# Attention probabilities turned by VectorE in 32x32 blocks, context by 32x32 products, fp32 scores of two heads at once

### Which function is being tuned?

```python
emb = silu(sin_emb(timestep)) @ W_ada + b_ada            # scale, shift
x = ln(src) * (1 + scale) + shift                         # [1024, 512]
q, k, v = (x @ W + b as 16 heads of 32)                   # per batch
scores = q / sqrt(32) @ k^T + attention_bias              # bias [16, 1024, 1024] fp32
scores = where(src_mask, -inf, scores)
probs = softmax(scores)
x = x + (probs @ v) @ Wo + bo
h = ln(x) * g2 + beta2
x = x + gelu2(h @ W1 + b1) @ W2 + b2                      # 512 -> 2048 -> 512
out = rotate(x, theta, phi)                               # pairs of columns
```

### What does the change do?

The step becomes a slot of two heads. The scores of a slot are four fp32 products with a contraction of 32, each in its own quarter of the array's rows; nothing is split or sent through DRAM for them. The exponentials of a row are turned by one VectorE instruction, each 32x32 block by itself, from SBUF to SBUF, which leaves keys on 32 partitions and the query blocks on the four partition quarters. The values are turned in the same way, written to DRAM and read back four times, so that each partition quarter holds them all. The context of a whole group is then made in a burst of 32x32 products, 16 of them per block of 32 keys, in the first slots of the next group (the last group in two bursts behind the last slot). The row sums' inverse is made once for a group. GpSimd takes over the low parts of the weights that VectorE made. Slot k+1's scores wait until both rows of slot k have left PSUM.

```diff
 def scores(k):
+    a, t, j = step_of(2 * k)
+    wait_if(pe, max_done, 2 * k)
     for half in range(2):
-        pe.matmul(out, qst[a % 2][:, j, t * P:(t + 1) * P], kst[a % 2][:, j, cols], start=True, stop=True)
+        for head in range(2):
+            rows = slice((2 * half + head) * DH, (2 * half + head + 1) * DH)
+            mm = pe.matmul(ps_s[head][:, half * CH:(half + 1) * CH], qpair[a % 2][rows, j // 2, t * P:(t + 1) * P],
+                           kpair[a % 2][rows, j // 2, :], start=True, stop=True)
-def turn(s):            # TensorE
-    for half in range(2):
-        for m in range(NK // 2):
-            tr = pe.transpose(ps_pT[half][:, m * P:(m + 1) * P], row[s % RING][:, kt * P:(kt + 1) * P], ident[:])
-def copy_out(eng, do, s, half):      # ScalarE 80 times, VectorE 48 times
-    do(probT[un % 2][:, j, half * (NK // 2):(half + 1) * (NK // 2), :], ps_pT[half][:].rearrange("p (m q) -> p m q", q=P))
+def turn(s):            # VectorE
+    a, t, j = step_of(s)
+    dve.wait_ge(exp_done, s + 1)
+    dve.transpose(pT[:, ROW_OF[a][t], j, :], row[s % RING][:]).then_inc(pT_done, 1)
-def context(w, tiles):
-    for kt in tiles:
-        for j in range(GH):
-            mm = pe.matmul(ps_ctx[j * DH:(j + 1) * DH, 0:P], vst[:, kt, cols], probT[w % 2][:, j, kt, :], ...)
+def burst(n, lo, hi):                # slots 1, 2, 3 of the next group: blocks 0-12, 12-24, 24-32
+    for b in range(lo, hi):
+        for j in range(GH):
+            for quad in range(GH):
+                out = ps_b[j * DH:(j + 1) * DH, quad, cols] if n < NG else bank[quad][j * DH:(j + 1) * DH, 0:DH]
+                mm = pe.matmul(out, vrep[quad * DH:(quad + 1) * DH, j, b, :],
+                               turned(a, tiles, j, b, quad), start=(b == 0), stop=(b == NB - 1))
-def store_parts(n), stack(n): q and k parts to DRAM and back, 12 times
+def store_v(a): sp.dma_start(vscr[a]..., vturn[...])
+def load_v(a):
+    for quad in range(GH):
+        sp.dma_start(vrep[quad * DH:(quad + 1) * DH]..., vscr[a]...)
 # TensorE, main loop
+for k in range(SLOTS):
+    a, i = divmod(k, GSLOTS)
+    if a and i == 0:
+        turn_rb(a - 1)
+    if a and i in BURST_AT:
+        burst(a - 1, *BURST_AT[i])
+    for _ in range(MM_AT.get(k, 0)):     # 12 in slots 0 to 6, 15 in slots 4 to 7 of groups 1 and 2
+        project(n, m, m + 1)
+    if k + 1 < SLOTS:
+        scores(k + 1)
+burst(NG - 1, 0, NB)                     # last group, first three tiles
+burst(NG, 0, NB)                         # its last tile
 # VectorE, main loop
+for k in range(SLOTS):
+    softmax_in(2 * k)
+    softmax_in(2 * k + 1)
+    if k:
+        turn(2 * k - 2)
+        turn(2 * k - 1)
```

More of the change, by code:

```diff
@@ L82, in wait_if, with step_of, proj_ends @@
         eng.wait_ge(sem, value)
+def step_of(s):
+    un, j = divmod(s, GH)
+    a, i = divmod(un, NT)
+    return a, ORDER[a][i], j
+def proj_ends():
+    ends, done = {}, 0
+    for k in range(SLOTS):
+        for _ in range(MM_AT.get(k, 0)):
+            done += 1
+            if done % PROJ_MM == 0:
+                ends.setdefault(k, []).append(len(START_PROJ) + done // PROJ_MM - 1)
+    return ends
 class Memory:
@@ L135, in build_program @@
     at_xT, at_xF = mem.room(16 * KB), mem.room(16 * KB)
[L136 to L142, removed]
+    at_kq = [mem.room(8 * KB) for _ in range(2)]
@@ L145, in build_program @@
+    at_wraw, at_wpart = mem.room(4 * KB), mem.room(12 * KB)
+    at_vrep, at_row_ring = mem.room(16 * KB), mem.room(RING * 4 * KB)
+    at_maskneg, at_cn, at_rb = mem.room(8 * KB), mem.room(8 * KB), mem.room(4 * KB)
+    at_pT = mem.room(ROWS * 16 * KB)
     xT = [[put(at_xT + p * 8 * KB, f"xT{p}", [P, KT, CH], F32R) for p in range(2)],
           [put(at_xF + p * 8 * KB, f"xF{p}", [P, KT, CH], F32R) for p in range(2)]]
-    kst = [put(at_kst[r], f"kst{r}", [KR, GH, S], F32R) for r in range(2)]
@@ L148, in build_program @@
[L148 to L156, removed]
@@ L157, in build_program @@
-    vst = put(at_v, "vst", [P, NK, D])
+    kpair = [put(at, f"kpair{r}", [P, GH // 2, CH]) for r, at in enumerate(at_kq)]
+    qpair = [put(at + 4 * KB, f"qpair{r}", [P, GH // 2, OWN]) for r, at in enumerate(at_kq)]
+    w_of = [[put(at_wpart + (2 * m + p) * 2 * KB, f"wqkv{m}_{p}", [P, KT, P], F32R) for p in range(2)] for m in range(3)]
+    raw_of = [put(at_wraw + m * 2 * KB, f"wqkv_raw{m}", [P, KT, P]) for m in range(2)]
+    vrep = put(at_vrep, "vrep", [P, GH, NB, DH])
+    vscr = [nc.dram_tensor(f"vscr{a}", [GH, DH, NB * DH], F32, kind="Internal").ap() for a in range(NG)]
@@ L166, in build_program @@
[L166 to L173, removed]
@@ L185, in build_program @@
-    w_part = [[put(a + p * 4 * KB, f"w_part{r}_{p}", [P, 2, D], F32R) for p in range(2)]
[L186 to L190, removed]
+    vfull = put(at_cn + 6 * KB, "vfull", [P, CH])
@@ new lines, in build_program @@
+    vturn = [put(at_cn + 2 * KB, "vturn", [P, NC, CH]), put(at_wpart, "vturn_last", [P, NC, CH])]
+    rb, rbT = put(at_rb, "rb", [P, NT, P]), put(at_rb + 2 * KB, "rbT", [P, NT, P])
+    pT = put(at_pT, "pT", [P, ROWS, GH, S])
+    silu = put(at_pT, "silu", [P, KT, ADA_W])
+    xfull = [put(at_pT + (4 + 2 * r) * KB, f"xfull{r}", [P, CH]) for r in range(2)]
+    ada_row = put(at_pT + 8 * KB, "ada_row", [P, 2 * P])
+    xin = [put(at_pT + (16 + 8 * c) * KB, f"xin{c}", [P, NK // 2, D]) for c in range(2)]
@@ new lines, in build_program @@
+    ada = put(at_pT + 32 * KB, "ada", [P, KT, 2 * D])
+    mask8 = put(at_pT + 64 * KB, "mask8", [P, NT, S], U8)
+    wo_raw = put(at_kq[0], "wo_raw", [P, KT, D])
+    wo = [put(at_xF + p * 8 * KB, f"wo{p}", [P, KT, D], F32R) for p in range(2)]
+    bo, b2 = put(at_wraw, "bo", [P, D]), put(at_wraw + 2 * KB, "b2", [P, D])
+    cT = [[put(at_kq[1] + (2 * r + p) * 2 * KB, f"cT{r}_{p}", [P, KT, P], F32R) for p in range(2)] for r in range(2)]
+    x2 = put(at_row_ring, "x2", [P, NT, D])
+    out_sb = put(at_row_ring + 8 * KB, "out_sb", [P, NT, D])
@@ new lines, in build_program @@
+    at_row0, at_row1, at_row2, at_row3, at_row4 = (at_pT + r * 16 * KB for r in range(ROWS))
+    hT = [put(at_row2 + p * 8 * KB, f"hT{p}", [P, KT, OWN], F32R) for p in range(2)]
+    u = [[put(at_row1 + (2 * r + p) * 2 * KB, f"u{r}_{p}", [P, OWN], F32R) for p in range(2)] for r in range(NU)]
+    sig = [put(at_row4 + (4 + 2 * r) * KB, f"sig{r}", [P, OWN]) for r in range(2)]
+    uf = [put(at_row4 + (8 + 2 * r) * KB, f"uf{r}", [P, OWN]) for r in range(2)]
+    hn, hfull = put(at_row4 + 12 * KB, "hn", [P, D]), put(at_row4 + 14 * KB, "hfull", [P, KT, P])
@@ L193, in build_program @@
+    w_raw = [put(a, f"w_raw{r}", [P, 2, D]) for r, a in enumerate((at_wpart + 4 * KB, at_wpart + 8 * KB, at_wpart, at_row4))]
+    w_part = [[put(a + p * 4 * KB, f"w_part{r}_{p}", [P, 2, D], F32R) for p in range(2)]
+              for r, a in enumerate((at_row0, at_row0 + 8 * KB, at_row3, at_row3 + 8 * KB))]
     ps_s = [nc.alloc_psum_tensor(f"ps_s{r}", [P, S], F32) for r in range(2)]
-    ps_pT = [nc.alloc_psum_tensor(f"ps_pT{r}", [P, CH], F32) for r in range(2)]
-    ps_x, ps_ctx = (nc.alloc_psum_tensor(n, [P, CH], F32) for n in ("ps_x", "ps_ctx"))
@@ L269, in freed @@
[L269 to L278, removed]
-        return [divmod(n, GH * NT) for n in range(count(max(s - 1, 0)), count(max(s, 0)))]
-    def proj_at(q, first):
-        i, at = divmod(q - first, PROJ_STEPS)
-        return i if at == 0 and 0 <= i < PROJ else None
-    def steps_of_unit(s, offset):
-        w = s // GH - offset
-        return w if 0 <= w < UNITS else None
@@ L302, in build_program @@
-    LAST_C_AT = STEPS + 7
+    ENDS = proj_ends()
+    PARTS = [(a, range(NT)) for a in range(NG - 1)] + [(NG - 1, range(NT - 1)), (NG - 1, range(NT - 1, NT))]
+    LATE = GSLOTS * (NG - 1)
+    SPLIT_WO_AT = {LATE + 2 + i: i for i in range(KT)}
     AHEAD = WRING - LAG + 1
@@ L305, in build_program, with negmax_at, sums_at, turned @@
     EARLY_U, EARLY_T = 2, 2
+    def negmax_at(s):
+        a, t, j = step_of(s)
+        return negmax[:, (a * NT + t) * GH + j:(a * NT + t) * GH + j + 1]
+    def sums_at(s):
+        a, t, j = step_of(s)
+        return rowsum[:, a % 2, t * GH + j:t * GH + j + 1]
+    def turned(a, tiles, j, b, quad):
+        parts, cols = slice(quad * DH, (quad + 1) * DH), slice(b * DH, (b + 1) * DH)
+        rows = [ROW_OF[a][t] for t in tiles]
+        if rows == list(range(rows[0], rows[0] + len(rows))):
+            return pT[parts, rows[0]:rows[0] + len(rows), j, cols]
+        assert rows == [0, 1, 3, 4]
+        two = pT[parts, 0:2, j, cols]
+        across, (step, n), inner = two.ap
+        return bass.AP(tensor=two.tensor, offset=two.offset, ap=[list(across), [3 * step, 2], [step, n], list(inner)])
     block = nc.Block()
@@ L384, in _ @@
[L384 removed]
             load_bias(0)
[L386 to L411 removed]
+            load_bias(1)
@@ new lines, in _ @@
+            load_wqkv(2)
+            for s in range(2, RING):
+                load_bias(s)
+            load_wqkv(3)
```

(245 more changed lines are left out.)

663 lines of the change are left out of this document (196 added, 467 removed).

### What does the profiler show before the change?

The page is one execution under the profiler, slowest core; times in us unless marked ns, Lnnn a source line. Parts: engine busy times, 40 slices in busy tenths (PEclk is TensorE's granted clock), DMA queues, the critical chain, the costliest instruction groups (busy, mean ns, idle before and its releaser), DMA issues.

```text
span 410.8 us, 6793 instructions; the slowest of 8 cores (399.5 to 410.8 us)
## 1 busy us (share of the span) xinstructions
PE 353.1 (86%) x2571; PEld 278.5 (68%) x2571; DVE 276.6 (67%) x481; ACT 210.3 (51%) x364; POOL 154.8 (38%) x82
## 2 busy tenths in 40 slices
PE   7697764999596899998989978677999999999992
PEld 7455553887374567776667766555779988888882
DVE  4597622288362968958779769899588456666447
ACT  3355601276362456765647757566685454554330
POOL 0055304704736645748754669476013000000000
PEclk9899895788766778888878889889899999999998
DMA  6993659347679565977587698992051033321002
GB/s 167 318 261 112 195 152 268 117 127 186 213 229 281 165 210 182 294 188 269 178 250 202 197 308 291 189 345 87 2 155 52 2 102 86 102 84 38 0 0 102
DMA packets 35823, 68.87 MB, mean 168 GB/s; under 512 B 2768, under 2 KB 15568, under 8 KB 35408
## 3 DMA queue, kind: packets, MB, share of 16 engines
q1 hardware_dynamic: 35792, 68.45, 55.3%
HBM read 61.10 MB, written 7.34 MB: 167 GB/s over the span
## 4 chain that ended last, share of the span: by engine, by line
PE 53%; DMA 22%; DVE 9%; issue 7%; SPq 5%; POOL 3%; ACT 2%; DVEq 0%; ACTq 0%
PE ps_s L670 11%; PE ps_pT L516 9%; DMA scr<-qk_part 8%; PE ps_s L507 6%; PE ps_ctx L537 5%; DMA row<-in_bias 5%; PE ps_pT L661 5%; PE ps_x L470 4%; DMA wv_raw<-in_Wv 3%; DMA kst<-scr 3%; DVE row L857 3%; PE ps_x L661 3%; POOL row L452 3%; DMA scr<-early_part 2%; PE ps_ctx L661 2%
## 5 line engine op out<-in xcount | busy, mean ns | idle before, releaser
L452 POOL TENSOR_TENSOR row<-row,maskneg 128x1024 f32<-128x1024 f32 x64 | 138.7, 2189 | 110.6 <-DMA row<-in_bias 110.6
L1114 ACT ACTIVATE row<-row,negmax 128x1024 f32<-128x1024 f32 x64 | 73.8, 1153 | 51.6 <-DVE negmax L857 51.5
L857 DVE CUSTOM_DVE_ANT_0 row<-ps_s,row 128x1024 f32<-128x1024 f32 x64 | 77.6, 1214 | 11.5 <-PE ps_s L507 10.0
L516 PE MATMUL ps_pT<-ident,row 128*128 128x128 f32 x512 | 79.9, 308 | 5.5 <-DVE probT L697 5.5
L516 PEld LDWEIGHTS ps_pT<-ident,row 128*128 128x128 f32 x512 | 70.9, 159 | 16.6 <-DVE probT L697 6.1
L507 PE MATMUL ps_s<-kst,qst 96*128 96x512 f32 x128 | 51.1, 487 | 33.3 <-DVE negmax L857 17.2
L697 ACT COPY probT<-ps_pT 128x512 f32<-128x512 f32 x80 | 45.6, 585 | 49.5 <-PE ps_pT L516 49.3
L507 PEld LDWEIGHTS ps_s<-kst,qst 96*128 96x128 f32 x128 | 25.0, 225 | 46.4 <-DVE negmax L857 22.9
L697 DVE COPY probT<-ps_pT 128x512 f32<-128x512 f32 x48 | 33.0, 688 | 27.0 <-PE ps_pT L516 26.7
L670 PE MATMUL ps_s<-w_part,u 128*128 128x512 f32 x192 | 45.9, 390 | 0.1
L537 PE MATMUL ps_ctx<-probT,vst 128*32 128x128 f32 x1024 | 45.5, 312 | 0.4 <-issue 0.4
(11 more groups left out here) (148 smaller groups left out, 441.3 us busy)
## 6 DMA issues: line engine op xcount, KB each, us to landing
row<-in_bias SPq DMA_DIRECT2D x64, 512.0 KB, 9.1
w_raw<-in_W SPq DMA_DIRECT2D x32, 256.0 KB, 3.2
scr<-qk_part SPq DMA_DIRECT2D x22, 256.0 KB
kst<-scr SPq DMA_DIRECT2D x8, 512.0 KB, 6.1
ada<-in_W_ada SPq DMA_DIRECT2D x4, 512.0 KB, 9.9
qst<-scr SPq DMA_DIRECT2D x4, 512.0 KB, 5.4
kst<-scr SPq DMA_DIRECT2D x8, 256.0 KB, 6.9
xin<-in_x SPq DMA_DIRECT2D x2, 512.0 KB, 6.3
```

What stands on the lines that cost most here:

```text
L452: pool.tensor_tensor(row[s % RING][:], row[s % RING][:], maskneg[:, (s // GH) % NT, :], ALU.add).then_inc(mask_added, 1)
L516: tr = pe.transpose(ps_pT[half][:, m * P:(m + 1) * P], row[s % RING][:, kt * P:(kt + 1) * P], ident[:])
L857: dve.tensor_tensor_reduce(row[s % RING][:], ps_s[s % 2][:], row[s % RING][:], -1.0, 3.0e38, ALU.add, ALU.min, negmax[:, s:s + 1]).then_in ...
L1114: act.activation(row[s % RING][:], row[s % RING][:], ACT.Exp, scale=-1.0, bias=negmax[:, s:s + 1], accum_out=rowsum[:, un % 2, j:j + 1]).t ...
```

### How fast was the old version?

| | |
|---|---|
| time, median of 3 runs | 413.29 us (412.93 to 413.86) |
| span of the profiled execution, slowest core (core 6) | 410.8 us |
| spans of all cores | 399.5 to 410.8 us |
| TensorE busy | 353.1 us (86%), 2571 matmuls |
| VectorE busy | 276.6 us (67%) |
| ScalarE busy | 210.3 us (51%) |
| GpSimd busy | 154.8 us (38%) |
| HBM read, written | 61.10 MB, 7.34 MB |

### Faster or slower?

The kernel now needs 20.6% more time.

The changed kernel takes 498.6 us (494.9 to 500.0, 4 runs) where the kernel before takes 413.1 us: 1.206 times as long, 95% interval 1.199 to 1.213. The profiled execution of the slowest core (core 7) spans 496.2 us.

What follows compares the result with a forecast made beforehand. VectorE was to set the pace: scores from 48 us, 32 slots 160 us, bursts 12 us, loads 5 us, last slot ending at 225 us; last context near 247 us, then 105 and 8 us: 360 us, range 342 to 390 us.

Steps and rivals of the forecast that it cites:

- Start of the scores at 48 us: Start of the kernel: without q and k going through DRAM, first scores start at about 48 us instead of 67.6 us.
- VectorE sets the slot, 5.0 us, a transposition at 1.2 us: Main loop: softmax input with readout 1.3 us, block transposition 1.2 us; a two-row slot 5.0 us, 32 slots 160 us.
- The forecast's strongest way to a slower kernel: Block transposition on VectorE: beside a busy GpSimd each takes 2.4 us, a slot 7.4 us, the kernel about 426 us.
- A burst of 192 is 5.2 us: Context bursts in the loop: 192 products issued every 27 ns take 5.2 us, with scores over 6 us.
- nine burst slots add 12 us: Slots holding context bursts: nine of them together lengthen the loop by some 12 us.
- The last two bursts, 14 us each, half of the first hidden: Behind the last slot, ending at 225 us: two bursts of 14 us, the first half overlapped; last context ends near 247 us.
- Bias rows and values, 5 us: DMA queues in the loop: bias rows and replicated values load close to what the queues carry, adding 5 us.
- Behind the last context, 105 us and 8 us more: Kernel's tail: the earlier kernel's 105 us stay, and three output projections that now come late add 8 us.

### Why was the prediction wrong?

The change lets VectorE turn the probabilities in 32x32 blocks and makes the context from 32x32 products. The forecast was 360 us, faster by 13%; measured was 498.6 us, slower by 21%. The main cause is the instruction supply of TensorE. The context of 32x32 products is 5120 matmul records (matmul instructions in the trace) with as many weight loads, where the context of before was 1024. TensorE takes 256 such instructions in 1.7 us and gets them in 3.45 to 4.0 us with the queues otherwise silent, and in up to 9.2 us beside bias and value transfers. With the same products made of half the instructions the kernel took 426.8 us, with half of the products left out 428.0 us, and with a quarter of the columns in the same number of instructions 498.3 us, as long as the changed kernel. The clock is out too: the same 128 records took 1.69 us at a granted clock of 1.00 and 2.39 us at 0.50, and the period was 3.45 us both times.

- **Start of the scores at 48 us, without q and k going through DRAM.** Right: 46.7 us, 21 us earlier than before.
- **VectorE sets the slot, 5.0 us, a transposition at 1.2 us.** Right outside the bursts and the waits for bias rows: 1.22 us measured, slots 4.6 us apart. The forecast's strongest way to a slower kernel, transpositions held up beside GpSimd to 2.4 us, did not come about; none shows idle time or a longer mean. The kernel got slower by another way.
- **"A burst of 192 is 5.2 us", nine burst slots add 12 us.** This step failed: the price of a context product was half of what it is. It took the 27 ns between 64 context records of before, from 304.1 to 305.8 us, as the price of a product. In the trace a record is half of an fp32 product: it counts 1024 of them where the code issues 512, and 5120 where it issues 2560. So 192 products are 384 records, 10.4 us at that price. The first burst of group 1 took from 103.95 to 117.9 us, 13.9 us in place of 5.2. Group 1's three bursts took some 31 us without the scores among them, 31 ns a record. So 27 ns for a record was nearly right, and that was luck: the 64 records of before ran without a pause, while here 128 records run in 1.69 us, 13 ns each, and a wait for instructions brings them to 27 ns. Between group 1's first scores that stand ahead of a burst (101.66 us) and the first behind the last (139.52 us) lie 38 us for three slots, in place of 19.
- **The last two bursts, 14 us each, half of the first hidden.** Same step. The last context ended at 371 us, 61 us behind the last scores, where the forecast had 22 us behind the last slot. At 27 ns for each of 2048 records the two bursts come to 55 us, and they took 57 us (from 313.8 us): the count alone doubles the term. The first of them began only 3.4 us behind the last scores, when the replicated values had come.
- **Bias rows and values, 5 us.** Too small. Reading the values back once took 17.9 us off. With nearly all of the context left out, the slots still took 189 us in place of 165 (160 of slots and these 5), and the chain of waits had 75 us for bias rows. In the changed kernel's chain three such waits, 13.8, 16.4 and 14.8 us long, start at 75, 146 and 221 us; each comes right behind the four loads of the values in the order of issue (with one of projection weights between them for the first two). A row is asked for again only when one has been turned, so rows can't be loaded further ahead while the slots stand still.
- **Behind the last context, 105 us and 8 us more.** 125 us measured, and 126 to 127 us in two of the runs with fewer instructions, so this does not hang on the bursts. The output projections that used to run under the last steps, and the layernorm behind them, end about 35 us behind the last context in place of 19, 16 us more in place of 8; the feed-forward part behind them took 90 us in place of 86.

The sum of the parts: the last context came 124 us later than forecast (371 against 247 us) and the rest took 12 us more (125 against 113 us), 136 of the 136 us between 496.2 us and 360 us. Halving the instructions gives back 72 us of the kernel's time, and leaving out nearly all of the rest another 39.5 us.

The trade as a whole: the change took the turning and its copies away and gained 21 us at the start, and without its bursts' instructions it stands 24 us below the kernel before (387.3 against 411.0 us, with most of the context left out). So the restructuring had something to give, and the form of the products took back about five times that.

What stays open: why a block of instructions takes 3.45 us with idle queues when its transfer lasts only 0.9 to 1.1 us, and whether data in the queues is what delays the transfer of a block in the loop, by up to 6.7 us. Values read back once left the pauses nearly as they were (47.0 us in place of 51.1), but bias rows still ran beside them; bursts in the loop without any bias transfer were not tried.

### What carries over to other kernels?

Count a product by the instructions that it makes, from the trace's records and not from the code, and multiply by the fetch's pace: here 256 instructions in 3.5 us, 13.5 ns each, double of what TensorE needs to run them in 32x32 form. Small products packed into the array cost their count and not their columns: a quarter of the columns changed nothing. From this it would follow that they belong spread between long matmuls, with buffers that allow it, and not in a burst on which the next scores wait; that was not tried here. A cost per instruction that is read from a short run holds for short runs only: 128 records in a row ran at 13 ns each, and a longer burst cost 27 ns each. Look at what it does after some hundred instructions.

### What did the runs show of the hardware?

- Instructions come in blocks of 256. From 319 to 371 us the queues carried 14 transfers of 16 KB and nothing else, and TensorE stopped after every 128 matmul records with their weight loads. The period was 3.45 us with fp32 products of 96 columns, 3.45 to 4.0 us with 32 columns, and 3.45 to 3.8 us with 16-bit products. It was 3.45 us at a granted clock of 1.00 and at 0.50 alike.
- The transfer of such a block is short and stands between two waits: from 319 to 371 us it lasted 0.9 to 1.1 us, 1.0 to 1.6 us behind the start of the block before and 1.4 to 1.6 us ahead of the next block's.
- The store of instructions ahead of TensorE was shallow: between 94.6 and 103.9 us it had only four transpositions and one slot's scores to do, and then it ran 142 context records (284 instructions) before the first pause. Behind the last slot it ran 210 records (420 instructions) before the first.
- The clock fell where TensorE stood idle for long. Windows of the changed kernel (length, busy time and count of PE, PEld, DVE, ACT and POOL, granted clock, DMA share, GB/s):

```profile
60.00:80.00 20.00, 15.78 (x78) 9.76 (x79) 19.19 (x26) 15.80 (x27) 20.00 (x11) 1.00 0.87 229
80.00:120.00 40.00, 17.31 (x454) 9.34 (x454) 22.46 (x28) 11.84 (x20) 21.45 (x11) 0.62 0.70 207
```

  With projections in every slot the granted clock was 1.00, the level of 2.4 GHz. From 80 to 120 us, where TensorE first waited for rows and then for instructions, the mean was 0.62, most of the time at the level of 1.2 GHz, and the eight records of a slot's scores took 2.09 us in place of 1.14 us. They took 2.09 us already at 92.49 us, behind a wait of 10.27 us and ahead of the first burst, so the fall was not the bursts' doing alone; and from 118 to 132 us, with pauses for instructions, the clock was 0.94.
- Small VectorE instructions that touch SBUF can take the time of a GpSimd addition: the 128x16 scaling of the row minima took 1.98 us with GpSimd busy through it. The 128x1024 block transposition, SBUF to SBUF, kept its 1.22 us beside the same additions.
